# A decoder layer on one core: affinities taken from the normalised rows, the last attention step ahead of the experts, the affine on ScalarE

## The diff under test

- The affinities of a row x + bv + attention/sum are taken as a sum: normalised row times centroids, times the standard deviation, plus the probability-weighted context times (Wv folded with the centroids), times the reciprocal sum, plus bv times centroids. The second transpose of the finished rows (`x2_t`) and its copy go.
- The key-bias shift of the scores is the ninth column of the same product; `query_shift` on VectorE goes.
- In a step, `q_part` moves ahead of `v_part`, the prefix comes one step earlier and is copied to SBUF by ScalarE; on GpSimd the row scales of group i-1 are taken at the start of step i.
- Group 7 has its probabilities, context product and value product around slot 0, ahead of the output product of slot 0.
- The affine of each slot moves from VectorE to ScalarE, behind the relus of the slot before. The hidden layers of odd slots use banks 1 and 2 in place of 2 and 3.

```diff
+            def base_affinity(n):
+                for j in range(GB):
+                    for k in range(KD):
+                        mm = matmul(bank[7][:, AT_W + j * (E + 1):AT_W + (j + 1) * (E + 1)],
+                                    xnTB[:, k, j * P:(j + 1) * P], cent_c[:, k, :], start=(k == 0), stop=(k == KD - 1))
+                mm.then_inc(S["b_aff_done"], 1)
...
+            def added_affinity(i):
+                pe.wait_ge(S["b_gT_ready"], i + 1)
+                for j in range(GB):
+                    mm = matmul(bank[7][:, j * E:(j + 1) * E], B["gT"][:, j * P:(j + 1) * P], Lm["fold"][:, 0:E],
+                                start=True, stop=True)
...
 def step_b(i):                       # TensorE
...
                 g_part(i)
-                if i - 2 in LAST_OF:
-                    prefix(LAST_OF[i - 2])
-                if i > 0:
-                    x2_t(i - 1, min(i + 3, G))
+                if i + 2 < G:
+                    q_part(i + 2)
+                added_affinity(i)
                 v_part(i)
+                if i - 1 in LAST_OF:
+                    prefix(LAST_OF[i - 1])
                 if i + 2 < G:
-                    q_part(i + 2, i - 1 if i > 0 else None)
-                else:
-                    affinity(i - 1, range(GB))
+                    base_affinity(i + 2)
...
             for i in range(G - 1):
                 step_b(i)
+            probs_t(G - 1)
             xT(0, 0)
+            g_part(G - 1)
             hidden(0, 0, 0)
-            probs_t(G - 1)
-            x2_t(G - 2, G)
-            g_part(G - 1)
-            prefix(LAST_OF[G - 3])
+            added_affinity(G - 1)
+            xT(1, 1)
             v_part(G - 1)
-            affinity(G - 2, range(GB))
...
+            hidden(1, 1, 0)
+            prefix(len(BATCHES) - 1)
+            xT(2, 2)
             y_part(0, 0)
-            pe.wait_ge(S["b_x2T_ready"], KD * (G - 1))
-            x2_t(G - 1, G)
-            xT(1, 1)
-            pe.wait_ge(S["b_aff_copied"], G - 1)
-            affinity(G - 1, range(GB))
-            hidden(1, 1, 0)
-            xT(2, 2)
-            prefix(len(BATCHES) - 1)
...
 def step_b(i):                       # ScalarE
...
                 exp_scores(i + 1)
-                if i > 0:
-                    copy_x2_t(i - 1)
+                if i + 2 < G:
+                    copy_q(i + 2)
+                if i - 1 in LAST_OF:
+                    exp_top(LAST_OF[i - 1])
+                    copy_prefix(LAST_OF[i - 1])
                 if i + 3 < G:
                     normalise(i + 3)
-                if i + 2 < G:
-                    copy_q(i + 2)
+                copy_affinities(i)
...
+            def affine(s, e):            # ScalarE, was on VectorE
+                act.wait_ge(S["d_xT_done"], s + 1)
+                if not isinstance(s, int) or s > 0:
+                    act.wait_ge(S["d_h_done"], 2 * s)
+                for k in range(KD):
+                    act_(xT_d[:, k, :], bank[0][:, k * P:(k + 1) * P], ACT.Identity, scale=L["ln_g"][:, bass.ds(e + k * E, 1)],
+                         bias=L["ln_b"][:, bass.ds(e + k * E, 1)]).then_inc(S["d_xT_ready"], 1)
...
-            def prepare(s, par, e):
+            def prepare(s, par, e, e_next=None):
                 relu(s, par, e, 0)
                 relu(s, par, e, 1)
+                if e_next is not None:
+                    affine(s + 1, e_next)
...
 def step_b(i):                       # GpSimd
+                if i > 0:
+                    rstd_2(i - 1)
+                if i + 2 < G:
+                    add_bv(i + 2)
                 if i + 3 < G:
                     rstd_b(i + 3)
-                if i + 1 < G:
-                    add_bv(i + 1)
-                if i == EARLY_GROUPS + 1:
-                    rstd_2(i)
                 for g in range(G):
                     if READY_AT.get(g) == i:
                         rows_out(g)
-                if i != EARLY_GROUPS + 1:
-                    rstd_2(i)
```

More of the change, by code:

```diff
@@ L95, in decoder_program @@
         abs_sum, twice_relu, ln_sum, sp_sum, exp_a, exp_a1, alpha = (piece(GB) for _ in range(7))
-        att_max, att_neg, att_sum, att_rcp = (piece(GB) for _ in range(4))
+        att_max, att_neg, att_sum = (piece(GB) for _ in range(3))
         att_nbias = piece(GB)
@@ L268, in hidden_bank @@
         def hidden_bank(par, half):
-            return bank[4 - 2 * par + half]
+            return bank[4 - 3 * par + half]
         class Slots:
@@ L453, in _ @@
             ln_rstd(pool, 1, 0)
+            pool.wait_ge(S["b_csum"], 1)
+            for k in range(KD):
+                nc.gpsimd.tensor_tensor(cent_c[:, k, 0:E], cent_sb[:, k, :], Rm["csum"], ALU.add).then_inc(S["b_centred"], 1)
+            nc.gpsimd.memset(Rm["hot"][:, BT * E:(BT + 1) * E], 0.0).then_inc(S["b_centred"], 1)
             pool.wait_ge(lns[1]["out"], GB)
@@ L478, in rows_out @@
                         .then_inc(S["r_early_out" if g < EARLY_GROUPS else "r_late_out"], 16)
[L480 to L484, removed]
+            pool.wait_ge(S["ld_wb"], 16 * 5)
             pool.wait_ge(S["tokens_set"], 2)
@@ L660, in fold_wk @@
                            start=(e == 0), stop=(e == KD - 1))
+                for k in range(KD):
+                    for e in range(KD):
+                        matmul(bank[7][:, 2 * C + 24 + k:2 * C + 25 + k], wq_sb[:, e, k * P:(k + 1) * P],
+                               bk_sb[:, e:e + 1], start=(e == 0), stop=(e == KD - 1))
                 for e in range(KD):
@@ L717, in xn_t, with q_part @@
                 transpose_b(xnB[n % 2], S["b_transposed"])
[L719 to L730, removed]
+            def q_part(n):
                 pe.wait_ge(S["b_xnT_ready"], KD * n + KD)
@@ L734, in q_part @@
                     mm = matmul(bank[4][:, :], wqk[:, k, :], xnTB[:, k, :], start=(k == 0), stop=(k == KD - 1))
[L735 to L738, removed]
+                mm.then_inc(S["b_q_done"], 1)
+            def base_affinity(n):
+                for j in range(GB):
+                    for k in range(KD):
+                        mm = matmul(bank[7][:, AT_W + j * (E + 1):AT_W + (j + 1) * (E + 1)],
+                                    xnTB[:, k, j * P:(j + 1) * P], cent_c[:, k, :], start=(k == 0), stop=(k == KD - 1))
+                mm.then_inc(S["b_aff_done"], 1)
             def scores(n):
@@ L772, in v_part, with fold_values @@
                            B["wv"], start=True, stop=True).then_inc(S["b_v_done"], 1)
[L774 to L781, removed]
-                    mm.then_inc(S["b_aff_done"], 1)
[L784 to L789, removed]
+            def added_affinity(i):
[3 more added lines that the diff above has]
+                                start=True, stop=True)
+                if i + 2 >= G:
+                    mm.then_inc(S["b_aff_done"], 1)
+            def fold_values():
+                for k in range(KD):
+                    matmul(bank[6][:, 0:E], wvT[:, k, :], cent_c[:, k, 0:E], start=(k == 0), stop=(k == KD - 1))
+                for k in range(KD):
+                    mm = matmul(bank[6][:, E:2 * E], bv_sb[:, k:k + 1].broadcast_to([P, P]), cent_c[:, k, 0:E],
+                                start=(k == 0), stop=(k == KD - 1))
+                mm.then_inc(S["b_fold"], 1)
             pe.wait_ge(S["a_resid"], 2 * (G - 1))
-            key_bias_row()
+            pe.wait_ge(S["b_centred"], KD + 1)
+            fold_values()
             xn_t(0)
@@ L853, in hidden @@
                 for half in range(2):
+                    if isinstance(s, int) and s == 1 and half:
+                        pe.wait_ge(S["b_x2"], GB * (G - 1) + 2)
                     for f in range(KF // 2):
@@ L1042, in copy_xn_t, with copy_affinities, copy_prefix @@
                     act_(xnTB[:, k, :], bank[k][:, :], ACT.Copy).then_inc(S["b_xnT_ready"], 1)
-            def copy_x2_t(n):
-                for k in range(KD):
-                    act.wait_ge(S["b_x2_transposed"], KD * n + k + 1)
-                    act_(xlTB[:, k, :], bank[k][:, :], ACT.Copy).then_inc(S["b_x2T_ready"], 1)
+            def copy_affinities(i):
+                act.wait_ge(S["b_aff_done"], i + 3)
+                first, last = 0 if i >= 0 else AT_W, AT_W + X_W if i + 2 < G else AT_W
+                act_(affs[:, i + 2, first:last], bank[7][:, first:last], ACT.Copy).then_inc(S["b_aff_copied"], 1)
+            def copy_prefix(n):
+                act.wait_ge(S["r_prefix"], n + 1)
+                if n > 0:
+                    act.wait_ge(S["r_pos"], BATCHES[n][0])
+                act_(Lm["ranked"], rank_bank(n)[:, 0:(BT + 1) * E], ACT.Copy).then_inc(S["r_prefix_copied"], 1)
             def exp_top(n):
@@ L1140, in _ @@
             copy_prT(G - 1)
-            copy_x2_t(G - 2)
+            affine(0, expert(0))
             copy_gT(G - 1)
-            exp_top(LAST_OF[G - 3])
             relu(0, 0, expert(0), 0)
             relu(0, 0, expert(0), 1)
+            copy_affinities(G - 1)
```

(98 more changed lines are left out.)

128 lines of the change are left out of this document (61 added, 67 removed).

## The program it belongs to

```python
x = x + mamba(layernorm(x))                    # projections, conv, softplus, scan, gate
xn = layernorm(x)
q, k, v = xn @ Wq + bq, ctx @ Wk + bk, ctx @ Wv + bv
x = x + softmax(q @ k.T) @ v                   # per block of 128 rows
aff = x @ centroids.T                          # 8 experts
e = argmax(aff)
h = relu((layernorm(x) * ln_g[e] + ln_b[e]) @ w1[e].T + b1[e])
y = x + h @ w2[e].T + b2[e]
x = x + (a * y + (1 - a) * x),  a = sigmoid(aff[e])
```

## The kernel as it stood

| what | value |
|---|---|
| median of 3 runs | 641.78 us (641.02 to 644.9) |
| the profiled execution's own time | 645.09 us |
| its span | 643.3 us |
| TensorE matmul busy | 566.3 us (88%) |
| VectorE busy | 518.8 us (81%) |
| ScalarE busy | 417.0 us (65%) |
| GpSimd busy | 283.4 us (44%) |
| one relu tile of 128x128 on ScalarE (L1106) | 367 ns, 234 of them |
| one affine tile of 128x128 on VectorE (L1572) | 406 ns, 78 of them |

### One profiled run, no edit

How to read it: one execution, slowest core, us unless ns; L and a number is a source line. 1 busy time by engine, 2 the same in 40 slices (tenths; PEclk the granted TensorE clock), 3 DMA queues, 4 the chain that set the end, 5 groups by cost and what they waited for, 6 DMA issues and landing times.

```text
span 643.3 us, 13251 instructions
## 1 busy us (share of the span) xinstructions
PE 566.3 (88%) x3790; PEld 502.9 (78%) x3790; DVE 518.8 (81%) x1205; ACT 417.0 (65%) x898; POOL 283.4 (44%) x275
## 2 busy tenths in 40 slices
PE   5968899998999777799957987999999999999992
PEld 4656677766766656678847987999999999999992
DVE  3769999999998876888853587889888898888883
ACT  4688887887877733667532265576776767767671
POOL 3103141340421534465772728457464554655631
PEclk8999999999999797899977898899999999999997
DMA  9700000000000000497467236456566565565700
GB/s 296 229 2 1 0 2 1 0 0 0 1 1 1 1 17 0 134 292 234 130 215 267 97 96 217 168 166 226 182 189 218 178 218 175 200 198 171 233 15 1
DMA packets 43740, 76.71 MB, mean 119 GB/s; under 512 B 3279, under 2 KB 31184, under 8 KB 43572
## 3 DMA queue, kind: packets, MB, share of 16 engines
q1 hardware_dynamic: 40020, 66.66, 32.4%
q0 software_dynamic: 3408, 8.53, 3.6%
q10 hardware_dynamic: 272, 1.05, 0.4%
HBM read 66.62 MB, written 10.52 MB: 120 GB/s over the span
## 4 chain that ended last, share of the span: by engine, by line
PE 54%; DVE 16%; ACT 12%; issue 9%; POOL 5%; DMA 2%; DVEq 1%; ACTq 0%; POOLq 0%; SPq 0%
PE bank L857 19%; PE bank L646 6%; PE bank L884 5%; PE bank L886 5%; PE bank L885 5%; PE bank L589 4%; DVE xc L1190 3%; POOL expert_rows L475 3%; PE bank L592 2%; ACT xnA L930 2%; ACT sp L961 2%; ACT sp L956 2%; DVE uu L1211 2%; DVE yv L1215 1%; PE bank L638 1%
## 5 line engine op out<-in xcount | busy, mean ns | idle before, releaser
L857 PE MATMUL bank<-arena,w 128*128 128x128 f32 x1248 | 148.2, 278 | 3.1 <-DVE arena L1572 3.1
L857 PEld LDWEIGHTS bank<-arena,w 128*128 128x128 f32 x1248 | 144.8, 194 | 4.0 <-issue 3.6
L1106 ACT ACTIVATE arena<-bank,lane_sb 128x128 f32<-128x128 f32 x234 | 68.9, 367 | 74.9 <-PE bank L857 73.7
L429 POOL TENSOR_TENSOR yv<-yv,gz 128x512 f32<-128x512 f32 x32 | 53.2, 1671 | 141.5 <-DVE yv L1215 141.5
L1595 DVE TENSOR_TENSOR w_lo<-w_sb,w_hi 128x1024 fp32r<-128x1024 f32 x78 | 97.6, 1253 | 1.5 <-ACT w_hi L1122 0.6
L884 PE MATMUL bank<-w_hi,hT_hi 128*128 128x256 f32 x312 | 93.5, 300 | 2.2 <-DVE arena L1602 1.7
L886 PE MATMUL bank<-w_hi,hT_lo 128*128 128x256 f32 x312 | 90.2, 289 | 0.0
L885 PE MATMUL bank<-w_lo,hT_hi 128*128 128x256 f32 x312 | 90.2, 289 | 0.0
L1122 ACT ACTIVATE w_hi<-w_sb 128x1024 fp32r x78 | 82.0, 1053 | 0.0
L531 POOL DMA_INDIRECT layer_out<-arena,scatter_cols x39 | 39.5, 1013 | 93.3 <-DVE arena L1610 87.5
L1190 DVE SCALAR_TENSOR_TENSOR xc<-bank,lane_sb,xc 128x508 f32<-128x508 f32 (+2 forms) x96 | 64.6, 736 | 10.1 <-ACT xc L936 9.9
(11 more groups left out here) (186 smaller groups left out, 1142.1 us busy)
## 6 DMA issues: line engine op xcount, KB each, us to landing
w<-in_w_t SPq DMA_DIRECT2D x39, 1024.0 KB, 5.3
w_sb<-in_w_t SPq DMA_DIRECT2D x8, 1024.0 KB, 7.8
x_flat<-expert_rows SPq DMA_DIRECT2D x39, 132.0 KB, 2.1
x_flat<-in_x SPq DMA_DIRECT2D x1, 3072.0 KB, 15.1
arena<-in_ctx_t SPq DMA_DIRECT2D x8, 256.0 KB, 3.0
arena<-in_ctx SPq DMA_DIRECT2D x8, 256.0 KB, 3.5
expert_rows<-arena SPq DMA_DIRECT2D x1, 1056.0 KB, 7.8
uu<-in_in_w_t ACTq DMA_DIRECT2D x1, 1024.0 KB, 6.6
```

What stands on the lines that cost most here:

```text
L429: nc.gpsimd.tensor_tensor(yv[:, c, :], yv[:, c, :], gz[par][:, c, :], ALU.mult) \
L857: mm = matmul(hidden_bank(par, half)[:, f * P:(f + 1) * P], w1_now[k][:, d * F + at:d * F + at + P], xT_d[:, d, :], start=(d == 0), stop=( ...
L1106: act_(hT_d[:, f, :], hidden_bank(par, half)[:, f % 4 * P:(f % 4 + 1) * P], ACT.Relu, bias=L["b1"][:, bass.ds(e * KF + f, 1)]).then_inc(S[ ...
```

## Measured

The edit saved 2.7% of the run time.

The kernel after takes 625.36 us (median, 624.55 to 629.19), the kernel before, with one more run beside it, 643.34 us. The ratio is 0.9729 (0.9666 to 0.9792), 18 us less. The profiled execution took 625.77 us, its span is 623.6 us.

What follows compares the result with a forecast made beforehand. TensorE was taken as not the only limit where the change acts: waits and order count too. First hidden layer 12 us earlier (4 in the steps, 8 idle), 12 more to the third, 3 given back: 621 us, 612 to 631.

Steps and rivals of the forecast that it cites:

- the first hidden layer: Hand-over to the experts: starts 12 us earlier in all, 8 us of that from the idle time before it.
- the rows sent between the early slots: Early slots: 3 us given back to rows of groups 4 to 7 that GpSimd must still send.
- Attention steps, 4 us forecast from a better order: Attention steps: 4 us less from order, with affinities and query copy no longer waiting; nothing gained in TensorE work.
- From the first to the third hidden layer, 36 us to 24: Early slots: 36 us pass now; about 20 needed, 24 taken with waits for ScalarE and GpSimd; 12 us more gained.
- The affine fits on ScalarE in the steady slots: Steady slots: two affine tiles a slot add about 22 us over 30 slots, ScalarE reaches 164, period stays.
- The way to the other side: Steady slots: affine ahead of the rounding stretches each by 0.8 us, giving back 25 us: 646 us; slower 0.03.

## Looking back

### Why the prediction came near, and which of its steps failed

The forecast was 621 us, 612 to 631, and 625.36 us were measured. The direction, the range and the place of the gain (ahead of the steady slots) held. Two of its steps came near in size and three missed. That the total came near is luck in part: the first hidden layer fell 7.4 us short of its forecast, and the rows sent between the early slots came out 7.7 us better than theirs.

- **Main cause.** The gain is the early slots and the hand-over to them. From the first hidden layer to the third 27.92 us became 17.45 us, which is over half of the 19.7 us by which the last hidden layer starts earlier. TensorE was busy 26.70 of the 27.92 us and is now busy 16.81 of the 17.45, and of these 9.9 us about 9 are work that left the stretch (197 instructions before, 128 after). Row transposes and affinity products went; a prefix went into the attention steps; the probabilities and context product of group 7 went ahead of the first hidden layer, where TensorE stands idle. That no waits opened in the thinner stretch is the work of the order. With group 7's probabilities and context product put back behind slot 0's hidden layer, and slot 0's output product ahead of the second one, at the same TensorE work, the time from attention to the last hidden layer was 354.4 us in place of 347.3, and the ratio to the kernel before rose from 0.973 to 0.983. It is the largest of the four parts that were put back one at a time. With the row transposes, the later prefixes and the affine on VectorE put back too, it took 370.1 us, more than the 365.9 us of the kernel before.
- **Attention steps, 4 us forecast from a better order.** Near. The last step starts 3.97 us earlier (316.88 against 320.85), but 1.07 us of it come from the first stage, so the steps gave 2.9. They gave it by order: TensorE is busy 2.2 us more in them, and its idle time is 5.1 us less, among it the wait of 2.71 us for the copied query. A full step is no shorter (9.56 us before, 9.67 after).
- **First hidden layer 12 us earlier, 4 from the steps and 8 from the idle time before it.** It was 4.6 us, and this is the term that failed most: the idle time did not go. TensorE still waits 7.04 us ahead of the first expert transpose (before 6.91, and 1.09 behind it). The last early row left GpSimd 10.0 us earlier, but the row load that waits for it could start only 6.9 us later (before 4.0 us). 2 MB of hidden weights were now requested at 321.1 us, 2.5 us ahead of that send and not 8 us; and the normalisation of the first slot took 2.64 us in place of 0.55, as it now ran beside VectorE's subtraction for the w2 rests (what rounding leaves of the output weights). With the second slot's weights loaded later and that subtraction moved, the row load could start 5.1 us behind the send, the normalisation took 0.57 us, and the first hidden layer came 4.0 us sooner behind the last send. The forecast moved one chain earlier and did not ask what it would then run beside.
- **From the first to the third hidden layer, 36 us to 24.** The start was misread: the forecast took the hidden layer at 378.23 us for the third, but it is the fourth, and the third is at 370.16. So 27.9 us passed and not 36; the stretch after the change was mis-sized too, 24 us against 17.5. The difference, 12 forecast and 10.5 measured, came near only since both ends were too long.
- **3 us given back to rows of groups 4 to 7 that GpSimd still sends between the early slots.** The opposite happened: from the third hidden layer to the last, 4.7 us more were won (251.27 against 246.61). Before, TensorE waited there 1.16 and 0.65 us for VectorE's affine and 3.12 and 2.11 us for rows from GpSimd; after, one wait of 4.35 us for GpSimd is left. With the affine alone back on VectorE, waits of 1.45, 0.71 and 1.00 us for it came back, and 3.9 us from the first to the last hidden layer.
- **The affine fits on ScalarE in the steady slots.** 164 us of 200 were forecast and 162.20 measured, with a slot of 6.66 us in both kernels. The way to the other side, a slot stretched by 0.8 us, did not occur.
- **What stays open.** The four parts put back (order, row transposes, prefixes, affine) are not additive: singly they cost 14.1 us, together, with group 7's transpose and the third prefix, 22.9. How much of the rest belongs to the affinities no longer waiting for the finished rows, and what the transposes and affinity products of groups 6 and 7 cost in the early slots by themselves, wasn't tried.

### What to carry to other kernels

Where two stages meet, first see whether the engine waits or works there: here it worked, and what helped was to take work out of the stretch, into idle time ahead of it where there was some. Then place each small product so that another piece of TensorE work lies between it and the one that needs its copy; at equal work this was worth 7 us here. When a chain is moved earlier, list what it will then meet: a bulk load requested just ahead of its last write, and a long VectorE instruction beside a GpSimd one, held back 4 of 10 us. And count the rows from the first to the last before a stretch is priced: one iteration read wrongly was an error of 8 us.

### What the runs showed of the hardware

- A GpSimd instruction of 128x256 that takes 0.55 us took 2.64 us beside two VectorE subtractions with two SBUF operands, which ran from 332.71 to 335.07 us; it started 0.07 us behind the first one and ended behind both, at 335.42. With the subtractions moved away it took 0.57 us. The Trainium skill, page "SBUF — State Buffer", section "SBUF: two separate sides", says that a VectorE instruction with two SBUF inputs and a GpSimd one that reads SBUF share a pair of ports as an exclusive lock for the whole instruction, and that the one that comes second "fully blocks". The trace agrees, and shows the GpSimd instruction held through both subtractions.
- An indirect row write landed later beside bulk loads: the row load behind it could start 6.9 us after the send with two loads of 1 MB requested 2.5 us ahead of it, and 5.1 us with one. With two loads requested 7.0 and 8.2 us ahead, in the kernels with the later prefix and before, it was 5.2 and 4.0 us. With the two requested 1.1 us behind the last send, in the kernel with the row transposes put back, the write took 4.1 us, but then the row load took 6.4 us in place of 2.1.
- Idle time of TensorE was followed by a lower clock. In the kernel after, the granted clock was 1.00 from 323 to 326 us, with TensorE busy 2.04 of 3 us; it was 0.56 from 326 to 333 us, where TensorE was busy 1.23 of 7 us, and 0.59 from 333 to 342 us. So the first hidden layer took 5.07 us where the third took 3.73:

```profile
326.00:333.00 7.00, 1.23 (x6) 0.76 (x5) 5.42 (x27) 3.47 (x10) 0.41 (x2) 0.56 0.75 257
333.00:342.00 9.00, 6.53 (x37) 6.53 (x38) 2.41 (x5) 2.30 (x7) 7.87 (x8) 0.59 0.73 253
342.00:350.00 8.00, 7.36 (x58) 6.67 (x56) 6.03 (x18) 4.16 (x12) 6.26 (x8) 1.00 0.99 394
```

The columns are the stretch, its length, the busy time of TensorE, its weight load, VectorE, ScalarE and GpSimd, the granted clock, the DMA share and GB/s. The level of 0.50 is 1.2 GHz and that of 1.00 is 2.4 GHz; a value between them is a mean over both.
